# Indirect transfers issued one per expert tile, fewer row signals, and the slots cleared in a later stage

## The edit

- The two clears of `slots` move from "given" to the SyncE queue of the `group_norm` stage; "given" no longer waits for `zeros` there.
- Part 1's scatter: ahead of transfer number j (from 0), GpSimd waits until part 0 has done `j * (tiles - 4) // MOVES` tiles (`MOVES` is 36, or 18 in m3). Part 0's gather: ahead of transfer j it waits until part 1 has done `j * (tiles - 5) // MOVES` tiles. Part 0's scatter and part 1's gather stay as they were.
- The due times of part 0's mixing and turning back (`FETCH` in place of `SENT`) are spread over part 1's tiles, and those of the first loads of a part in SyncE's queue are later.
- ScalarE signals the normed rows once for three chunks, and `kept_ready` once for all.

```diff
+    FETCH = [(tiles - 4) * COST] * (PARTS - 1) + [SENT]
+    MOVES = NP * top
...
-                        yield fetched_at[b] + (i + 1) * SENT / TP + 4
+                        yield fetched_at[b] + (i + 1) * FETCH[b] / TP + 4
...
-                                              scale=scale[b][outputs - 1][:, j:j + 1]).then_inc(tokens_ready[b], 1)
+                        if j % CH == CH - 1:
+                            last.then_inc(tokens_ready[b], 1)
...
-                        pool.wait_ge(tokens_ready[b], n + 1)
+                        if n % CH == 0:
+                            pool.wait_ge(tokens_ready[b], n // CH + 1)
                         for k in range(top):
+                            before = (n * top + k) * (tiles - 4) // MOVES
+                            if b > 0 and before > 0:
+                                pool.wait_ge(pre_ready, (b - 1) * tiles + before)
                             pool.indirect_dma_start(slots[b], bass.IndirectOffsetOnAxis(ap=slot_at[b][k][:, n:n + 1], axis=0), tokens[b][:, n, :],
...
                         for k in range(top):
+                            if b < PARTS - 1:
+                                pool.wait_ge(pre_ready, (b + 1) * tiles + (n * top + k) * (tiles - 5) // MOVES)
                             pool.indirect_dma_start((tokens[b] if k == 0 else others[b])[:, n, :], None, results[b],
...
-                        yield expert_at[b] + (i - 2) * G * COST
+                        yield expert_at[b] + max((i - 2) * G, i * 0.1 - 2) * COST
...
+            @block.sync
+            def _(sp):
+                for target, source in clears:
+                    sp.dma_start(target, source).then_inc(cleared, 16)
...
-                    sp.wait_ge(zeroed, 1)
-                    for b in range(PARTS):
-                        sp.dma_start(slots[b].rearrange("(a p) c -> p a c", p=128),
-                                     zeros[:, :].rearrange("p (a c) -> p a c", a=1).broadcast_to([128, SLOTS[2], C])).then_inc(slots_cleared, 16)
```

More of the change, by code:

```diff
@@ L261, in clear_padding, with group_norm @@
     return last
-def group_norm(nc, P, XN, high, low, full, weights, weights_high, weights_low, weights_loaded, tables, tables_rounded, tables_loaded):
+def group_norm(nc, P, XN, high, low, full, weights, weights_high, weights_low, weights_loaded, tables, tables_rounded, tables_loaded, clears, cleared):
     with Stage(nc, "gn") as s:
@@ L937, in part @@
                             act.wait_ge(scale_ready[b], 1)
-                        act.activation(tokens[b][:, j, :], rows[b][:, j, 0:C], ACT.Identity, bias=shift[b][outputs - 1][:, j:j + 1],
-                                       scale=scale[b][outputs - 1][:, j:j + 1]).then_inc(tokens_ready[b], 1)
+                        last = act.activation(tokens[b][:, j, :], rows[b][:, j, 0:C], ACT.Identity, bias=shift[b][outputs - 1][:, j:j + 1],
+                                              scale=scale[b][outputs - 1][:, j:j + 1])
+                        if j % CH == CH - 1:
+                            last.then_inc(tokens_ready[b], 1)
                     if second:
                         yield norm_at[b] + 17
-                        act.wait_ge(tokens_ready[b], NP)
+                        act.wait_ge(tokens_ready[b], TP)
                         for j in range(NP):
-                            act.activation(rows[b][:, j, 0:C], rows[b][:, j, 0:C], ACT.Identity, bias=shift[b][0][:, j:j + 1],
-                                           scale=scale[b][0][:, j:j + 1]).then_inc(kept_ready[b], 1)
+                            last = act.activation(rows[b][:, j, 0:C], rows[b][:, j, 0:C], ACT.Identity, bias=shift[b][0][:, j:j + 1],
+                                                  scale=scale[b][0][:, j:j + 1])
+                        last.then_inc(kept_ready[b], 1)
                     if top == 2:
@@ L1121, in part @@
                     for i in range(TP + 1):
-                        yield fetched_at[b] + (i + 1) * SENT / TP + 3
+                        yield fetched_at[b] + (i + 1) * FETCH[b] / TP + 3
                         if i < TP and top == 2:
@@ L1126, in part @@
                             if second and i == 0:
-                                dve.wait_ge(kept_ready[b], NP)
+                                dve.wait_ge(kept_ready[b], 1)
                             for n in chunks:
@@ L1786, in build @@
             sums = s.ps("sums")
-            params_loaded, zeroed, parts_ready, summed = map(s.sem, ("params_loaded", "zeroed", "parts_ready", "summed"))
+            params_loaded, parts_ready, summed = map(s.sem, ("params_loaded", "parts_ready", "summed"))
             with nc.Block() as block:
@@ L1805, in _ @@
                 def _(dve):
-                    dve.memset(zeros[:, :], 0.0).then_inc(zeroed, 1)
+                    dve.memset(zeros[:, :], 0.0)
                     dve.wait_ge(params_loaded, 16)
@@ L1835, in build @@
                 group_norm(nc, P, U, high, low, full, wqkv[:, :], flat(wqkv_high), flat(wqkv_low), conv_loaded,
-                           (masks_in, side_in), (masks_sb, query_side_sb), masks_loaded)
+                           (masks_in, side_in), (masks_sb, query_side_sb), masks_loaded,
+                           [(slots[b].rearrange("(a p) c -> p a c", p=128), zeros[:, :].rearrange("p (a c) -> p a c", a=1).broadcast_to([128, SLOTS[2], C]))
+                            for b in range(PARTS)], slots_cleared)
             Q, K = (lsb(n, [128, ROWS, W], F32, side="right") for n in ("Q", "K"))
```

## The program it belongs to

```
logits = norm(x) @ gate                     # per token, 8 experts
w, idx = top_k(softmax(logits), k)          # k = 2, 1, 2 in the three mixtures
y      = sum_k w_k * (act(norm(x) @ W1[idx_k]) @ W2[idx_k])
x      = x + y
```

## The kernel as it stood

| | |
|---|---|
| median of 3 runs (lowest, highest) | 2157.62 us (2156.24, 2164.02) |
| the profiled execution's own time | 2165.72 us |
| its span, first to last instruction | 2163.9 us |
| TensorE busy, of the span | 1487.3 us (69%) |
| VectorE, ScalarE, GpSimd busy | 43%, 35%, 24% |
| granted TensorE clock, mean | 0.818 |

### One profiled run, no edit

One profiled execution on the slowest core, in us unless ns is written; L12 is line 12 of the kernel. 1 busy time (PEld: TensorE's weight loads), 2 busy tenths in 40 slices (PEclk: granted clock), 3 DMA queues, 4 the chain that ended last, 5 costly groups with the idle time before them and its releaser, 6 DMA issues. The chain is left out here.

```text
span 2163.9 us, 32519 instructions
## 1 busy us (share of the span) xinstructions
PE 1487.3 (69%) x10028; PEld 1361.1 (63%) x10028; DVE 941.1 (43%) x2554; ACT 748.5 (35%) x2013; POOL 527.2 (24%) x680
## 2 busy tenths in 40 slices
PE   2899988889723975818899994874477474058370
PEld 2799988889723975804789883764276243058370
DVE  5455555443221322426655534222823856124242
ACT  3211233331151643507344444542613425024130
POOL 2200155442066032060000005133110002721415
PEclk8899999878955986958899996886788786579695
DMA  6000000000231231110000002221000000213122
GB/s 213 1 1 1 7 21 22 20 19 6 111 120 52 61 81 51 52 44 1 1 1 1 1 13 100 64 67 42 0 0 0 0 0 18 67 53 100 53 67 80
DMA packets 98677, 87.16 MB, mean 40 GB/s; under 512 B 11976, under 2 KB 90836, under 8 KB 97120
## 3 DMA queue, kind: packets, MB, share of 16 engines
q1 hardware_dynamic: 87008, 61.66, 9.3%
q0 software_dynamic: 11520, 23.62, 3.7%
HBM read 45.38 MB, written 35.13 MB: 37 GB/s over the span
## 5 line engine op out<-in xcount | busy, mean ns | idle before, releaser
L879 PE MATMUL m_pre<-m_xg,m_own 128*128 128x128 f32 x1776 | 256.3, 291 | 92.0 <-issue 40.5
L879 PEld LDWEIGHTS m_pre<-m_xg,m_own 128*128 128x128 f32 x1776 | 235.6, 206 | 96.8 <-issue 94.8
L1161 POOL DMA_INDIRECT slots<-U,m_slot_at x180 | 173.8, 965 | 294.0 <-DVE m_slot_at L1063 181.4
L1170 POOL DMA_INDIRECT U<-results,m_slot_at x108 | 102.2, 946 | 448.1 <-DMA results<-m_y 417.0
L973 ACT ACTIVATE m_h<-m_pre,m_own 128x128 f32<-128x128 f32 x544 | 155.3, 370 | 153.3 <-PE m_pre L879 82.2
L891 PE MATMUL m_out<-out_a,m_h 128*128 x1032 | 152.4, 286 | 64.3 <-issue 34.7
L891 PEld LDWEIGHTS m_out<-out_a,m_h 128*128 128x128 f32 x1032 | 136.8, 201 | 65.8 <-issue 65.8
L1329 PE MATMUL at_mixed<-at_v,at_probs 128*128 128x130 f32 x1296 | 176.9, 275 | 0.0
L1329 PEld LDWEIGHTS at_mixed<-at_v,at_probs 128*128 128x128 f32 x1296 | 172.7, 191 | 4.5
L1374 ACT ACTIVATE at_probs<-at_scores 128x384 f32<-128x384 f32 x216 | 105.3, 490 | 152.6 <-PE at_scores L1344 151.6
L1386 DVE TENSOR_REDUCE at_peaks<-at_sampled 128x1 f32<-128x512 f32 (+1 forms) x180 | 113.3, 637 | 59.1 <-PE at_sampled L1312 58.8
(11 more groups left out here) (325 smaller groups left out, 3499.5 us busy)
## 6 DMA issues: line engine op xcount, KB each, us to landing
m_x_in<-slots SPq DMA_DIRECT2D x58, 256.0 KB
results<-m_y SPq DMA_DIRECT2D x58, 256.0 KB, 2.4
slots<-zeros SPq DMA_DIRECT2D x2, 2816.0 KB, 23.5
l_queries<-l_parts SPq DMA_DIRECT2D x256, 18.0 KB, 1.9
slots<-U,m_slot_at POOLq DMA_INDIRECT x180
X<-in_x SPq DMA_DIRECT2D x1, 2304.0 KB, 10.8
out<-X SPq DMA_DIRECT2D x1, 2304.0 KB, 7.0
in_a<-in_w SPq DMA_DIRECT2D x1, 2064.0 KB, 7.9
```

What stands on the lines that cost most here:

```text
L879: last = pe.matmul(pre[n % 2][:, c * 128:(c + 1) * 128], own[n % RING][:, c * 128:(c + 1) * 128], xg[n % RING][:, :], start=True, stop=True)
L1161: pool.indirect_dma_start(slots[b], bass.IndirectOffsetOnAxis(ap=slot_at[b][k][:, n:n + 1], axis=0), tokens[b][:, n, :], None).then_inc(la ...
L1170: pool.indirect_dma_start((tokens[b] if k == 0 else others[b])[:, n, :], None, results[b], bass.IndirectOffsetOnAxis(ap=slot_at[b][k][:, n ...
```

## Timing with the edit

New time over old: 0.9225, so faster.

The changed kernel takes **1987.59 us** (1966.7 to 1997.16, 4 runs), the kernel before, on the same chip, 2159.27 us (2156.24 to 2164.02). The ratio, taken from the fast ones of these runs alone and so not the quotient of the two medians, is 0.9225, 95% interval 0.9153 to 0.9297; later, beside the experiments, it was 0.9202 (0.9131 to 0.9272). I had forecast 2000 us, in a range of 1950 to 2120.

What follows compares the result with a forecast made beforehand. It took GpSimd's back-to-back indirect transfers, beside which tiles nearly stop, to bound the kernel. Sum: 2165.7 - 197.6 + 45 - 6.0 + 0.7 = 2007.8, with 8.1 us off for the median about 2000 us, range 1950 to 2120.

Steps and rivals of the forecast that it cites:

- The stall and its cure: Beside back-to-back GpSimd indirect transfers TensorE's news comes late and tiles nearly stop; spacing the transfers removes the six stalled stretches.
- Loss now, 197.6 us, and 45 us given back: Six tile stretches last 253 us for 55.4 us of work; 180 spaced transfers give back 0.25 us each.
- Mixing and turning back, 0 us: Part 0's mixing and turning back move beside part 1's tiles, their number unchanged, TensorE staying busy: 0 us.
- The boundary of the parts, 0 us: Part 1's first load waits for its whole scatter, yet arrives in time: 0 us, bound +3.3 in m7, +1 in m1.
- Clears, -6.0 us: Stage "given" ends at 12.85 instead of 18.03 us plus 0.85; `group_norm` hides 16.4 us of issue: -6.0 us.
- Signals, +0.7 us: A scatter starts after three normed rows instead of one; once it waited for ScalarE's row, two rows of 0.37 us.
- From the profiled time to the median, -8.1 us: The profiled execution before the change was 8.1 us above the runs' median, taking the sum 2007.8 to about 2000 us.
- The rule on VectorE's copies: Each spaced transfer would be held up by a 430 ns VectorE copy, 7 us in m7, sum 2007; not adopted.
- Rival 1: Each indirect transfer holds up TensorE's news wherever it stands, so price goes with number: 2045 to 2152 us, chance 0.27.
- Rival 2: Engines starve for instructions only in a burst, so spacing cures everything and nothing is given back: 1955 us, chance 0.12.
- Rival 3: Spaced transfers leave TensorE idle often enough that its clock stays at 0.5, slowing tiles: 2250 us, chance 0.06.
- Rival 4: The new waits don't bite, being met in advance: no gain, 2152 us; no chance of its own.

Runs made afterwards that it cites:

- the last kernel above: Kernel with a 128 x 384 memset between overlapped transfers, plus part 0's mixing put where the gather has landed and turning back 3 us later: 1943.03 us.
- bunches of 6: Changed kernel, but six indirect transfers go back to back before the next six wait for their tiles, same number and mean density: 2094.91 us.
- the fixed pause: Changed kernel with a GpSimd memset between overlapped transfers instead of waits on tiles; 64, 224 and 384 elements: 2105.15, 1978.08 and 1956.80 us.
- the pause of 384 elements: Changed kernel with a 128 x 384 GpSimd memset between overlapped transfers instead of waits on tiles: 1956.80 us, ratio 0.9117.
- the plain transfers: Kernel without spacing, its 180 overlapped indirect transfers replaced by plain ones of the same size to and from consecutive rows, back to back: 1931.45 us.

## Afterwards

### Why the prediction was right, point by point

**The stall and its cure.** Right. Without spacing nothing is gained in the tiles, with it 150.8 us, where the sum had 197.6 - 45 = 152.6.

**Loss now, 197.6 us, and 45 us given back.** In the six windows 745 records more were made: 48.75 tiles of 1.92 us in m1 and m3, 44.4 of 1.47 in m7, together 158.8 us. So 38.8 us of the loss stayed, 0.22 us for a transfer against the 0.25 taken (44 us and 0.24 with m7's 217 records from the place that matches the earlier trace rows). The size was right by luck, for **the reason was not**: I had spread it as a price over all 180 transfers, and none of them has it where they are apart. Against the last kernel above, the windows beside gathers lack 49, 29 and 79 records, 6.1 and 3.6 tiles of 1.92 us and 9.9 of 1.47, 33 us of it. Some of that is the bunch of 7 to 9 at each gather's start (8.7 to 13.2 us by the kernel without it), the rest mixing, bunches in m7, and the lower clock that follows a bunch. How the rest divides among these was not separated further. The sentence of the prediction that four transfers would "go as a small burst" was right about the mechanism and short on its size: they delay TensorE's news, which keeps the later ones' conditions met.

**Mixing and turning back, 0 us.** Wrong by 3 us in all: TensorE's wait there rose from 2.6 to 8.2 us in m1 and from 3.7 to 5.4 in m7, and fell from 4.5 to nothing in m3. I counted instructions and took a row in which their number fitted; I didn't ask which instruction of VectorE stands ahead of each mixing now. In time it is small; as a lead it was worth most, since the last kernel came of it.

**The boundary of the parts, 0 us.** Right: in m1 and m7 the products around the boundary start 1.0 to 2.9 us apart, as before; in m3 one more such distance is 2.7 instead of 1.9 us.

**Clears, -6.0 us.** It was -7.1, because `X` landed in 9.8 us. Nothing in `group_norm` grew: it lasts 23.7 us before and now. It had less to hide than the 16.4 us of the sum: SyncE's queue held the two clears for 8.7 us there, with no load of `X` ahead of them.

**Signals, +0.7 us.** The one scatter that waits for ScalarE's row is m3's first. From the stage's start to it were 16.0 us before and are 17.2 now: +1.2 (GpSimd's wait for ScalarE rose from 59.3 to 60.6), and m3's tile 0 comes 1.5 us later. In m1, where it waits for VectorE, 19.8 and 19.7.

**From the profiled time to the median, -8.1 us.** The profiled run of the changed kernel was the slowest of its four, 9.6 us above their median. The attention stage, at a clock of 0.88 in it, is one reason. For the runs without a profile only the mean clock is known: 0.859 in the fastest, 0.847 in the slowest.

**The rule on VectorE's copies.** The Trainium skill, SBUF — State Buffer, section "Who interferes with whom", would have a copy hold GpSimd's transfers up; the sum by it was 2007. Transfers took 952, 958 and 1206 ns (shortest, median, longest), before 954, 958 and 1206, now that they stand among the copies. A delay for the whole 430 ns of a copy doesn't show: the mean rose from 965 to 975 ns, with 28 of the 180 over 1 us instead of 10. The measurement decides.

**Rivals.** Rival 1, price by number, fell with bunches of 6 and with the fixed pause. Rival 2 gave 1955 us if spacing cured all, and the pause of 384 elements measured 1956.8; but as starving in any burst of GpSimd it doesn't fit the plain transfers, issued twice as densely without a stall. In an indirect burst no run excludes it, but rows that the prediction did not use speak against it, and against my words "TensorE's news": VectorE's own chain of small instructions, each of which waits for the one before, is late too. Ahead of m7's tile 0, before (beside part 1's burst) and in the changed kernel (behind the burst):
```profile
1876.33 0.18 DVE L1088 TENSOR_TENSOR m_weight<-m_behind,m_weight 128x18 f32<-128x18 f32 x1 [1.13 <-DVE m_weight L1087]
1877.73 0.18 DVE L1083 TENSOR_SCALAR m_summed<-m_behind 128x18 f32<-128x18 f32 x1 [1.22 <-DVE m_weight L1088]
1879.13 0.27 DVE L1087 RECIPROCAL m_weight<-m_summed 128x18 f32<-128x18 f32 x1 [1.22 <-DVE m_summed L1083]
```
```profile
1769.86 0.18 DVE L1098 TENSOR_TENSOR m_weight<-m_behind,m_weight 128x18 f32<-128x18 f32 x1
1770.07 0.18 DVE L1093 TENSOR_SCALAR m_summed<-m_behind 128x18 f32<-128x18 f32 x1
```
One step every 1.40 us beside the burst, every 0.21 us without it. So it is the news of other engines as well, one piece about every 1.4 us. What inside the chip an indirect transfer takes from the engines' signals stays open: the runs show its kind and its pace, not its place. Rival 3: the granted clock was 0.87 to 0.96 in the six windows, never near 0.5. It fell to 0.66 for 10 us behind m1's bunch. Rival 4: 67 waits for `m_pre`.

### What to carry to other kernels

A stream of GpSimd indirect transfers beside TensorE work cost it little from 1.57 us apart on, left it 441 of 1183 records at 1.40 and 260 at 1.25: space them, by a wait on the consumer's progress or by a small filler. Look at each stream's start, where waits are already met, and at what went just before it: a spaced stream right behind a burst kept the burst's delay alive. An average pace isn't enough, because bunches of 6 brought back 108 of 151 us. When work is moved by due times, read which instruction stands in front of it on each engine; its count doesn't tell. And judge small edits by the stretch of the trace they touch: here an untouched stage moved the time by 30 us.

### What the runs showed of the hardware

- The step is sharp. From 1.25 to 1.40 us between indirect transfers the tile stretches fell only from 601.8 to 564.1 us, at 1.57 us they were 426.8.
- Beside a back-to-back burst one signal after another came through about every 1.40 us, VectorE's to itself included.
- Plain GpSimd transfers of the same 128 rows of 512 bytes took 0.54 us of GpSimd and held nothing up; indirect ones took 0.95.
- The other direction of interference was visible. Beside the memsets of 384 elements VectorE's copy of `own` took 538 ns at the median and up to 975, against 430 in the earlier trace rows and, beside the changed kernel's scatter, which has no memsets, again 430:
```profile
L1119 DVE COPY m_own<-in_a x26: 408/538/975, 621.5 to 666.7; 128x516 f32 x26
```
- The same instructions of the attention stage ran at a granted clock of 0.86 in one execution and 0.97 in others.
